# First layer's queries: key-side copies on GpSimd, ternary scaling on ScalarE, ternary rounding in two VectorE operations

## What was changed

The copy of the high parts goes from VectorE to GpSimd: 16 copies ahead of the sum over the partitions, 16 behind it. The scaling of each weight goes from VectorE to ScalarE, in place in f32, beside pieces 19, 21 and 23. VectorE takes the reciprocal behind piece 18, clips in one operation and rounds in a second, one of the six operations beside each of pieces 20 to 25. The order is now clip, then round, where it was round, then clip.

```diff
--- before.py
+++ after.py
@@ -229,7 +229,8 @@
             "sum_ready", "mx_read", "max_ready", "row_ready", "row_set", "low_dve", "low_pool", "out_set", "part_sum",
             "dif_ready", "dif_set", "ks_set", "kd_set"))
         ct_turned, ct_out, ct_low, o_mm, o_added = (both(n) for n in ("ct_turned", "ct_out", "ct_low", "o_mm", "o_added"))
-        w_abs, w_sum, w_round, w_quant = sem("w_abs"), sem("w_sum"), sem("w_round"), sem("w_quant")
+        w_abs, w_sum, w_scale, w_scaled, w_clip, w_quant = (sem(n) for n in (
+            "w_abs", "w_sum", "w_scale", "w_scaled", "w_clip", "w_quant"))
         xs_sq, xs_max, xs_root, xq_ready = sem("xs_sq"), sem("xs_max"), sem("xs_root"), sem("xq_ready")
         y_mm, y_silu, y_h, h_sq, h_root, h_q, h_turned, h_T, y3_mm, y3_added = (sem(n) for n in (
             "y_mm", "y_silu", "y_h", "h_sq", "h_root", "h_q", "h_turned", "h_T", "y3_mm", "y3_added"))
@@ -264,7 +265,8 @@
 
         PIECE_AT = [1, 2, 4, 5, 7, 8]
         MEAN_AT = [8, 11, 14]
-        TERNARY_AT = 18
+        SCALE_AT = [19, 21, 23]
+        TERNARY_AT = [20, 21, 22, 23, 24, 25]
         KV_GROUPS = [(b, list(range(4 * g, min(4 * g + 4, LT)))) for b in range(BATCH) for g in range(4)]
 
         def query_cols(buf, h, th):
@@ -372,10 +374,20 @@
                 nc.gpsimd.tensor_tensor(low, whole, high, ALU.subtract).then_inc(x_low[0], 1)
 
 
+            def query_copy(n):
+
+                pool.wait_ge(q_high[0], n + 1)
+                nc.gpsimd.tensor_copy(query_cols(q2, n // TH, n % TH)[0:D],
+                                      query_cols(q1, n // TH, n % TH)[0:D]).then_inc(q_copy[0], 1)
+
+            for n in range(MEAN_AT[-1] + 2):
+                query_copy(n)
             pool.wait_ge(w_abs, 3)
             done(nc.gpsimd.partition_all_reduce(wsc[:, 1, 0:3], wsc[:, 0, 0:3], P, bass.bass_isa.ReduceOp.add))
             nc.gpsimd.tensor_scalar(wsc[:, 2, 0:3], wsc[:, 1, 0:3], 1.0 / (C * FF0), 1e-5,
                                     ALU.mult, ALU.max).then_inc(w_sum, 1)
+            for n in range(MEAN_AT[-1] + 2, H * TH):
+                query_copy(n)
 
             def key_differences(l):
                 pool.wait_ge(q_mm[l], H * TH)
@@ -495,6 +507,10 @@
                         act.wait_ge(d_ff0, 48)
                         nc.scalar.activation(junk, w_f[w], ACT.Abs, accum_out=wsc[:, 0, w:w + 1]).then_inc(w_abs, 1)
                         act.wait_ge(w_abs, w + 1)
+                    if n in SCALE_AT:
+                        w = SCALE_AT.index(n)
+                        act.wait_ge(w_scale, 1)
+                        nc.scalar.activation(w_f[w], w_f[w], ACT.Copy, scale=wsc[:, 3, w:w + 1]).then_inc(w_scaled, 1)
 
             def queries1():
                 for n in range(H * TH + 3):
@@ -1153,11 +1169,6 @@
                 high = query_cols(q1, n // TH, n % TH)
                 nc.vector.tensor_tensor(high[D:P], src[D:P], high[D:P], ALU.subtract).then_inc(q_low[l], 1)
 
-            def query_copy(n):
-
-                nc.vector.tensor_copy(query_cols(q2, n // TH, n % TH)[0:D],
-                                      query_cols(q1, n // TH, n % TH)[0:D]).then_inc(q_copy[0], 1)
-
             def attention(l):
                 def chunk(it, c, at, first=False):
 
@@ -1322,18 +1333,11 @@
             def ternary_weight(n, part):
 
                 if part == 0:
-                    if n == 0:
-                        dve.wait_ge(w_sum, 1)
-                        done(nc.vector.reciprocal(wsc[:, 3, 0:3], wsc[:, 2, 0:3]))
-                    else:
-                        dve.wait_ge(w_quant, n)
-                    nc.vector.tensor_scalar(w_f[n], w_f[n], wsc[:, 3, n:n + 1], ROUND, ALU.mult, ALU.add).then_inc(w_round, 1)
-                elif part == 1:
-                    dve.wait_ge(w_round, 2 * n + 1)
-                    nc.vector.tensor_scalar(w_f[n], w_f[n], -ROUND, 1.0, ALU.add, ALU.min).then_inc(w_round, 1)
+                    dve.wait_ge(w_scaled, n + 1)
+                    nc.vector.tensor_scalar(w_f[n], w_f[n], 1.0, -1.0, ALU.min, ALU.max).then_inc(w_clip, 1)
                 else:
-                    dve.wait_ge(w_round, 2 * n + 2)
-                    nc.vector.tensor_scalar(w_t[n], w_f[n], -1.0, None, ALU.max).then_inc(w_quant, 1)
+                    dve.wait_ge(w_clip, n + 1)
+                    nc.vector.tensor_scalar(w_t[n], w_f[n], ROUND, -ROUND, ALU.add, ALU.add).then_inc(w_quant, 1)
 
             def ternary():
 
@@ -1524,11 +1528,13 @@
             keys_low()
             for n in range(H * TH):
                 query_low(0, n)
-                query_copy(n)
                 if N_FROM + n < len(PREP[0]):
                     prep_low_part(0, N_FROM + n)
-                if TERNARY_AT <= n < TERNARY_AT + 9:
-                    ternary_weight((n - TERNARY_AT) // 3, (n - TERNARY_AT) % 3)
+                if n == TERNARY_AT[0] - 2:
+                    dve.wait_ge(w_sum, 1)
+                    nc.vector.reciprocal(wsc[:, 3, 0:3], wsc[:, 2, 0:3]).then_inc(w_scale, 1)
+                if n in TERNARY_AT:
+                    ternary_weight(TERNARY_AT.index(n) // 2, TERNARY_AT.index(n) % 2)
             attention(0)
             project(0)
             ternary()
```

## The program it belongs to

```python
def _L0_xattn_ref(hidden_q, kv_c, Wq, w_kc_q, w_kc_kv, W_qr, W_kr, Wo):
    q_hk = (hidden_q @ Wq.T).reshape(b, s, H, K)
    q_big = jnp.einsum('bshk,hkq->bshq', q_hk, w_kc_q)
    ...
    q_r = jnp.einsum('bshq,hqr->bhsr', q_big, W_qr)
    k_r = jnp.einsum('bld,hdr->bhlr', kv_rope, W_kr)
    attn = jax.nn.softmax(jnp.einsum('bhsr,bhlr->bhsl', q_r, k_r), axis=-1)
    ...

def weight_quant(w):
    scale = 1.0 / jnp.clip(jnp.mean(jnp.abs(w)), EPS, None)
    return jnp.clip(jnp.round(w * scale), -1, 1) / scale

def bitlinear(x, w):
    xn = rmsnorm(x)
    xq = xn + jax.lax.stop_gradient(activation_quant(xn) - xn)
    wq = w + jax.lax.stop_gradient(weight_quant(w) - w)
    return jnp.einsum('bsi,oi->bso', xq, wq)

h = jax.nn.silu(bitlinear(x, w1)) * bitlinear(x, w2)
return bitlinear(h, w3)
```

## The kernel as it stood

| what | us |
|---|---|
| time, median of 3 runs | 1521.54 (1517.79 to 1522.18) |
| time of the profiled execution | 1521.33 |
| span of the profiled execution | 1519.1 |

### Profiler output for the unedited kernel

One profiled execution on the slowest core, in us unless ns is written; L12 is line 12 of the kernel. 1 busy time (PEld: TensorE's weight loads), 2 busy tenths in 40 slices (PEclk: granted clock), 3 DMA queues, 4 the chain that ended last, 5 costly groups with the idle time before them and its releaser, 6 DMA issues.

```text
span 1519.1 us, 47915 instructions
## 1 busy us (share of the span) xinstructions
PE 1414.4 (93%) x15842; PEld 897.2 (59%) x15842; DVE 966.1 (64%) x2718; ACT 1008.5 (66%) x1807; POOL 784.1 (52%) x708
## 2 busy tenths in 40 slices
PE   6896999999999999766999899999999999989998
PEld 6642566666666666636455366666666666764554
DVE  6458655555555554789899855555555555575555
ACT  2453888888888886464455688888888888641111
POOL 5001566666666666000899766666666666640000
PEclk7599999999999999899999899999999999989999
DMA  8020000000000001300000100000000000300000
GB/s 289 1 84 0 2 0 0 0 0 0 0 0 0 0 0 33 163 1 1 11 1 1 58 2 0 0 0 0 0 0 0 0 0 0 124 1 1 1 15 15
DMA packets 5850, 30.44 MB, mean 20 GB/s; under 512 B 841, under 2 KB 2889, under 8 KB 3625
## 3 DMA queue, kind: packets, MB, share of 16 engines
q1 hardware_dynamic: 5796, 29.70, 5.6%
HBM read 28.65 MB, written 1.05 MB: 20 GB/s over the span
## 4 chain that ended last, share of the span: by engine, by line
POOL 47%; issue 22%; PE 17%; DVE 9%; ACT 2%; POOLq 1%; DMA 1%; SPq 0%; DVEq 0%; ACTq 0%
POOL r_w L391 38%; POOL r_w L402 4%; PE psum L1036 2%; PE psum L1037 2%; PE psum L1038 2%; POOL r_w L406 2%; POOL r_ctx L402 2%; PE psum L1069 1%; PE psum L730 1%; DMA r_w<-in_kcos 1%; POOLq L390 1%; PE psum L1072 1%; PE psum L1071 1%; DVE pr L1146 1%; POOL r_ctx L406 1%
## 5 line engine op out<-in xcount | busy, mean ns | idle before, releaser
L391 POOL TENSOR_TENSOR r_w<-pr 128x512 bf16<-128x512 f32 x512 | 533.4, 1043 | 304.8 <-ACT pr L535 285.0
L535 ACT ACTIVATE pr<-psum 128x512 f32<-128x512 f32 x768 | 458.3, 597 | 100.1 <-PE psum L872 63.6
L893 PE MATMUL psum<-v,r_w 128*128 (+2 forms) x3328 | 379.5, 192 | 0.0
L889 PE MATMUL psum<-v,pr 128*128 (+1 forms) x3072 | 357.1, 193 | 2.3 <-DVE r_ctx L1199 1.3
L891 PE MATMUL psum<-v,pr 128*128 (+1 forms) x3072 | 350.5, 193 | 0.0
L889 PEld LDWEIGHTS psum<-v,pr 128*128 128x128 bf16 x3072 | 288.5, 97 | 94.7 <-issue 25.9
L891 PEld LDWEIGHTS psum<-v,pr 128*128 128x128 bf16 x3072 | 283.8, 97 | 75.4
L871 PE MATMUL psum<-r_q,k 128*128 (+2 forms) x832 | 316.6, 380 | 6.5 <-issue 0.4
L872 PE MATMUL psum<-r_q,k 65*128 (+2 forms) x832 | 318.3, 383 | 0.0
L893 PEld LDWEIGHTS psum<-v,r_w 128*128 128x128 bf16 (+1 forms) x3328 | 307.0, 98 | 0.0
L1169 DVE CUSTOM_DVE_ANT_0 r_w<-psum,r_w 128x401 bf16<-128x401 f32 x512 | 294.3, 577 | 0.0
(11 more groups left out here) (250 smaller groups left out, 2363.3 us busy)
## 6 DMA issues: line engine op xcount, KB each, us to landing
r_q<-in_wq SPq DMA_DIRECT2D x2, 2048.0 KB, 22.1
r_q<-in_kcq SPq DMA_DIRECT2D x2, 1536.0 KB, 20.9
r_w<-in_ff SPq DMA_DIRECT2D x3, 1024.0 KB, 6.9
r_q<-in_down SPq DMA_DIRECT2D x2, 1088.0 KB, 10.1
r_w<-in_gate SPq DMA_DIRECT2D x2, 1056.0 KB, 6.0
r_q<-in_up SPq DMA_DIRECT2D x2, 1056.0 KB, 6.6
r_ctx<-in_wo SPq DMA_DIRECT2D x1, 2048.0 KB, 31.5
r_q<-in_wo SPq DMA_DIRECT2D x1, 2048.0 KB, 13.1
```

The costliest lines, as they stand in the source:

```text
L391: nc.gpsimd.tensor_tensor(exp_low[0:rows, slot, :], exp_f[slot][0:rows], exp_high[slot][0:rows], ALU.subtract).then_inc(low_pool[l], 1)
L535: nc.scalar.activation(exp_f[SLOT_OF[t]][0:ROWS[t]], psum[0:ROWS[t], BANK_OF[t], :], ACT.Exp).then_inc(exp_done[l], 1)
L889: pe.matmul(psum[:, 4, at:at + V1], high, vt[:, 0:V1], start=t == 0 and j == 0, stop=False, skip_group_check=True)
L893: last = pe.matmul(psum[:, 4, at:at + V1], low, vt[:, 0:V1], start=False, stop=t == LT - 1, skip_group_check=True)
```

## Timing with the edit

The edit hardly moved the run time (+0.39%).

The changed kernel takes 1525.44 us (median; lowest 1517.06, highest 1533.08), the kernel before 1519.44 us (1511.68 to 1524.40) in the same comparison. The ratio is 1.0039, with a 95% interval of 1.0021 to 1.0057: slower by about 6 us. Forecast was 1518.2 us, some 3 us faster.

The account below looks back on a forecast made before the run. TensorE bounds the pieces up to 118.9 us, then VectorE at about 2.2 us per piece. Attention near 143.3 instead of 146.24 gains about 3 us, 0.5 more if the clock falls less: 1518.2 us, range 1514.5 to 1522.5.

Parts of the forecast that it names:

- The step that failed: GpSimd, ahead of the sum over the partitions: 16 copies at 1 us each, sum about 1.2 us later, at 120.1 us.
- A second step: GpSimd and VectorE holding each other up adds about 1.5 us; first key difference ends near 143.3 us and attention starts there.
- forecast were 19.7: Stage behind the known scale: sum at 120.1 us, piece 31's low part ends near 139.8 instead of 144.6.
- ScalarE's scalings: Pieces 20, 22 and 24: scalings of 1.9 us hold back high and low parts; piece pairs take about 3.9 us, 120 to 136.
- The strongest way to the other side: Behind 120.1 us, GpSimd copies and ternary operations exclude each other: last copy at 147, attention at 149, time 1524 us.

## Looking back

### Why the prediction was wrong

The prediction was 3 us faster, and the kernel became about 6 us slower (ratio 1.0039, 1.0021 to 1.0057).

**The main cause** is when GpSimd changes over from ordinary operations to the sum over the partitions, from which the scale of the ternary weights is made. The change puts 16 copies ahead of that sum. (Times "behind the read-out" below are counted from the start of ScalarE's last read-out of the absolute values, since the stages ahead of it vary.) The change of configuration comes in program order, behind them, and takes 5.8 us in which GpSimd runs nothing (112.7 to 118.5 us of the trace after); in the kernel before it stood at 36.8 us, inside a wait of 74.5 us, and cost nothing. So the scale of the ternary weights, for which VectorE and ScalarE both wait, was known at 125.9 instead of 118.9 us. With one single copy of 0.60 us moved in the kernel before, and nothing else of the change, the same came: scale 14.9 us behind the read-out (7.9 before, 14.7 in the changed kernel), attention 42.2 us behind it (35.2 before, 42.2 in the changed kernel), time ratio 1.0039 (1.0010 to 1.0069). With those 16 copies back on VectorE and the rest of the change left in, the attention began 36.1 us behind the read-out and the ratio was 0.9982 (0.9951 to 1.0014). The Trainium skill, "GPSIMD Engine Reference", section "Instruction dispatch", says that the first call of a freshly loaded GpSimd function also pays a load of about 6 us that no instruction of the profile shows. By that rule, the trace agrees: 5.77 us "issue" idle, behind two MODIFY_POOL_CONFIG of 4 ns.

**The step that failed** was "GpSimd copies 16 high parts ahead of it, and the sum then comes about 1.2 us later". For the copies themselves that came near: the 16th was done 1.3 us behind the values that the sum needs, though a copy took 0.61 us and not 1. What had no term in the forecast was the change of configuration between the last copy and the sum, and it took 5.77 us. The row of the kernel before showed only the idle time behind the sum (6.79 us), because the change ahead of it fell into a wait. Measured: scale 7.0 us later.

**A second step was too small.** The forecast put all hold-ups between GpSimd and VectorE at 1.5 us and let the attention begin at the end of GpSimd's first key difference. It began 5.6 us later than that, since VectorE's first key sum, 0.56 us before, took 6.98 us beside GpSimd's four key differences (6.66 us). Before, VectorE was so late that this sum fell beside the last difference only; with its copies gone it is on time, and meets the first. That this costs, and not only looks so, came out when the key sums were placed clear of the differences. With nothing else altered in the changed kernel, the attention began 37.7 instead of 42.2 us behind the read-out, and the ratio fell from 1.0039 to 0.9967 (0.9944 to 0.9990). With the 16 copies also back on VectorE, the attention began at 30.8 us, against 36.1 with the copies back alone, and the kernel was faster than the one before, ratio 0.9943 (0.9916 to 0.9970). Both kernels gained more than these starts explain: the second began the attention 4.4 us earlier than the kernel before (35.2) and took 8.7 us less by its ratio. The rest is open. The Trainium skill, "SBUF — State Buffer", section "Who interferes with whom", states that a VectorE instruction with two SBUF inputs contends with a GpSimd instruction that reads SBUF, and the key sum is such a one; the trace agrees for this key sum. The section "SBUF: two separate sides" of the Trainium skill's page "SBUF — State Buffer" states that, for such a pair, the one that starts first has the shared port pair for its whole instruction, and the other fully blocks. By that rule, the key sum would wait for one difference, 1.7 us here; measured were 6.8 to 7.2 us, the length of four, and the measurement decides. But it does not always come so: in the second attention of the changed kernel, key sums of 0.82 and 1.11 us ran beside the same four differences. Why the one waited for all four and the others did not is open.

**What came out near the forecast, in part by luck.** Behind the known scale, the stage became shorter: the last low part ends 20.3 us behind the scale, against 25.7 before; forecast were 19.7, and up to 1.5 more for collisions. But the reason given does not hold for most of the stage. The forecast was that ScalarE's scalings (forecast 1.9 us each, measured 2.0) hold back the high parts, so that two pieces take 3.9 us. They held VectorE up once, by 1.83 us. From 128.68 to 143.86 us VectorE had no idle time and set the pace itself, with a low part of 0.69 us and a ternary operation of 1.23 to 1.55 us per piece: two pieces took 4.6, 4.1 and 4.0 us. ScalarE waited for TensorE there, and TensorE for the low parts. That 3.9 is nearly right is luck. Collisions of copies and ternary operations were small on VectorE's side: the first two ternary operations took 1.55 us instead of 1.21. GpSimd's copies, 0.61 us ahead of the sum, took up to 1.61 us beside them.

**The sum as it came out**: scale 7.0 us later, the way from it to the last low part 5.4 us shorter, from the end of the last low part to the first matmul 5.5 us longer (1.62 before, 7.16 after): 7.1 us later on the clock of the span, 0.2 of which lie ahead of the read-out. The strongest way to the other side that the prediction named, that copies and ternary operations exclude each other, gave nearly the right time (1524 us) for a reason that the runs do not bear out.

### What to carry to other kernels

Before an ordinary GpSimd operation is put ahead of a library one, look for the change of configuration (POOLq MODIFY_POOL_CONFIG) in the source line's instructions, and at what idle time hides it: here it was free inside 74 us of waiting, and cost 5.5 us on the critical path behind one 0.6 us copy, and 5.8 us behind sixteen. When an engine is relieved, ask what its next operations will now run beside: the key sum that had come late enough to be cheap came on time, and waited for four GpSimd operations in a row. When a stage comes out as long as forecast, look which engine has no idle time in it, before the reason is believed. Where early stages vary by as much as the effect, count stages from a common event instead of from the start of the span.

### What the runs showed of the hardware

- GpSimd's change to the sum over the partitions takes 5.4 to 5.8 us from the end of an ordinary operation to the start of the sum. From the start of the sum to the next ordinary operation it is 7.1 to 8.0 us, in every kernel here.
- A VectorE tensor_tensor of two bf16 SBUF operands (0.57 us when it meets none of them) waited for four GpSimd tensor_tensor operations in a row (6.7 us) in six kernels, where its record starts from 0.1 us ahead of the first of them to 0.3 us behind its start (6.78 to 7.20 us). It is no rule for every meeting: in the kernel before it took 0.56 us beside the last of the four, with VectorE copies of 0.95 to 1.41 us beside the others, and in the second attention of the changed kernel it took 0.82 us, begun 1.3 us behind the start of the first. What decides this was not tried.
- Between 60 and 75 us the granted clock was 0.50 in some executions and 1.00 in others, of whatever kernel, and moved the first query piece by 10 us:

```profile
60.00:75.00 15.00, 15.00 (x67) 10.63 (x67) 4.54 (x9) 4.91 (x9) 0.00 (x0) 0.50 0.00 1
```

```profile
60.00:75.00 15.00, 15.00 (x112) 9.80 (x110) 5.08 (x12) 8.29 (x16) 0.00 (x0) 1.00 0.01 1
```

The first is the kernel before, the second the one with a single copy moved (length, busy time of PE, PEld, DVE, ACT and POOL, granted clock, DMA share, GB/s). TensorE is busy throughout in both, with 67 and with 112 matmuls.
